# A cross-attention and sign-weight block on eight cores: sign weights loaded last, eight value-output pairs held, a new order of steps

### What does this kernel compute?

```python
x = x + tanh(g_xattn[0]) * attention(layernorm(x), ctx, ctx, mask, wq, wk, wv, wo)   # x (4, 512, 1024), ctx (4, 64, 1024)
x = x + tanh(g_ffn[0]) * ffn(layernorm(x), weight, bias, gate_w, in_scale, out_scale)

def attention(query, key, value, mask, wq, wk, wv, wo):      # 32 query heads, 8 key heads, 128 per head
    q, k, v = rope(query @ wq), rope(key @ wk), value @ wv
    attn = softmax(q @ k.T / sqrt(128) + mask)               # 64 keys
    return (attn @ v).reshape(...) @ wo

def ffn(x, weight, bias, gate_w, in_scale, out_scale):       # 8 experts
    routing = softmax(x @ gate_w.T)
    return x * (routing @ in_scale) @ sign(weight).T * (routing @ out_scale) + bias
```

### What was edited?

The room in SBUF is dealt out anew: `w_sign` lies where the split query weights were (`w_hi`, `w_lo`), so its writing waits for the last query product instead of the last scores; `xs_hi` and `xs_lo` get tiles of their own, and `x1n_t` lies in `rows` instead of `w_raw`. Eight pairs of value-output products are held instead of six. The tokens `x` are read again in two loads that are waited for one by one, tile 1 ahead of the first sign weights and tile 0 ahead of the last pair's value-output weights, where both stood ahead of pair 13. The order of steps is new, and with it the order of the stream; the estimates that the list scheduler uses are altered a little.

```diff
-VW_BUFS = 6
+VW_BUFS = 8
...
 ORDER_OF_WORK = """
-    W0.19 X0 X1 k0 v0 q0.0 v1 q0.1 q1.0 q1.1 k1 q2.0 k2 k3 k4 k5 q2.1 k6 q3.0 k7 q3.1 q4.0 KF v2 q4.1 q5.0 q5.1 q6.0 v3 v4 v5 S0 v6 U0 q6.1
-    S1 q7.0 U1 v7 q7.1 T0 q8.0 q8.1 q9.0 S2 q9.1 q10.0 T1 q10.1 U2 VF q11.0 q11.1 S3 o0.0 T2 q12.0 o0.1 U3 o1.0 q12.1 S4 o1.1 o2.0 T3 o2.1
-    U4 o3.0 q13.0 o3.1 S5 T4 q13.1 q14.0 q14.1 U5 q15.0 q15.1 o4.0 o4.1 S6 T5 o5.0 U6 PV0.0 o5.1 S7 o6.0 T6 s0 o6.1 U7 PV0.1 PV0.2 PV0.3
-    o7.0 s1 T7 o7.1 PV0.4 PV1.0 PV1.1 PV0.5 s2 o8.0 PV0.6 PV1.2 PV1.3 o8.1 PV0.7 PV1.4 PV0.8 o9.0 o9.1 s3 o10.0 PV1.5 PV1.6 PV1.7 o10.1
-    o11.0 o11.1 o12.0 PV0.9 PV0.10 s4 PV0.11 o12.1 s5 o13.0 PV1.8 PV1.9 o13.1 s6 o14.0 o14.1 o15.0 PV0.12 o15.1 PV0.13 PV0.14 PV0.15 PV1.10
-    PV1.11 PV1.12 PV1.13 PV1.14 PV1.15 Y0 s7 L0 R0 Y1 I0 O0 L1 F0.0.0 R1 F0.0.1 I1 F0.1.0 O1 F0.1.1 F1.0.0 F1.0.1 F1.1.0 F1.1.1
+    W0.19 X0 k0 X1 q0.0 v0 k1 q0.1 q1.0 k2 q1.1 q2.0 q2.1 k3 k4 k5 k6 q3.0 k7 q3.1 KF q4.0 q4.1 q5.0 v1 q5.1 v2 v3 S0 q6.0 U0 q6.1 q7.0 S1
+    v4 T0 v5 v6 U1 v7 q7.1 q8.0 S2 q8.1 VF T1 U2 q9.0 q9.1 o0.0 q10.0 o0.1 T2 S3 o1.0 U3 q10.1 o1.1 q11.0 T3 S4 q11.1 q12.0 q12.1 U4 o2.0
+    q13.0 q13.1 o2.1 S5 o3.0 o3.1 U5 T4 q14.0 q14.1 o4.0 q15.0 S6 q15.1 o4.1 o5.0 U6 T5 PV0.0 PV0.1 o5.1 S7 PV0.2 U7 T6 PV0.3 o6.0 o6.1
+    PV0.4 o7.0 T7 o7.1 o8.0 o8.1 PV1.0 o9.0 o9.1 PV0.5 PV0.6 s0 PV0.7 PV1.1 o10.0 o10.1 o11.0 PV1.2 PV0.8 s1 PV1.3 o11.1 o12.0 PV1.4 PV0.9
+    o12.1 PV1.5 s2 PV0.10 PV0.11 o13.0 PV1.6 o13.1 o14.0 PV0.12 PV0.13 o14.1 s3 o15.0 o15.1 s4 PV1.7 PV1.8 s5 PV0.14 PV0.15 PV1.9 PV1.10
+    PV1.11 PV1.12 s6 s7 Y0 PV1.13 PV1.14 L0 PV1.15 R0 I0 O0 Y1 F0.0.0 L1 F0.0.1 R1 F0.1.0 I1 F0.1.1 O1 F1.0.0 F1.0.1 F1.1.0 F1.1.1
 """
...
+X_BEFORE = {("o", PAIRS - 1, 0): 0, ("s", 0): 1}
...
-    w_hi, w_lo = (sb(name, [P, SPLIT, WIDTH], F32R) for name in ("w_hi", "w_lo"))
...
     queries = ExitStack()
+    w_hi, w_lo = (sb(name, [P, SPLIT, WIDTH], F32R, queries) for name in ("w_hi", "w_lo"))
...
-    late_vw = [[sb(f"vw_{part}{i}", [P, D], F32R, late) for i in range(EARLY_VW, VW_BUFS)] for part in ("hi", "lo")]
-    vw_hi, vw_lo = vw_hi + late_vw[0], vw_lo + late_vw[1]
-    w_sign = sb("w_sign", [P, KT, D], F32R, late)
...
+    w_sign = sb("w_sign", [P, KT, D], F32R)
+    for i in range(EARLY_VW, VW_BUFS):
+        vw_hi.append(sb(f"vw_hi{i}", [P, D], F32R))
+        vw_lo.append(sb(f"vw_lo{i}", [P, D], F32R))
...
-    x1n_t = [w_raw[:, t].rearrange("p (k t) -> p k t", t=P) for t in range(NT)]
+    x1n_t = [rows[:, t].rearrange("p (k t) -> p k t", t=P) for t in range(NT)]
...
-            if step == ("o", PAIRS - 3, 0):
-
+            if step in X_BEFORE:
+
+                t = X_BEFORE[step]
                 sp.wait_ge(t_done, GROUPS)
-                for t in range(NT):
-                    sp.dma_start(x[:, t], a["x"][tile_cols(t), :]).then_inc(x_back, 16)
+                sp.dma_start(x[:, t], a["x"][tile_cols(t), :]).then_inc(x_back[t], 16)
             load(step)
...
-            act.wait_ge(s_done, GROUPS)
+            act.wait_ge(half_done, finished(("q", PAIRS - 1, 1)))
             nc.scalar.activation(w_sign[:, k], raw_of(("s", k)), ACT.Sign).then_inc(sign_ready, 1)
...
+            elif p == EARLY_VW + 2:
+
+                act.wait_ge(s_done, GROUPS)
```

More of the change, by code:

```diff
@@ L77 @@
 SPLIT_AT = {step: n for n, step in enumerate(SPLITS)}
-PE_US = {"W": 0.107, "X": 0.9, "q": 2.57, "k": 0.86, "v": 0.86, "KF": 1.75, "VF": 0.9, "S": 1.3, "U": 0.45, "T": 0.45, "o": 0.86, "s": 0.0, "PV": 1.28,
+PE_US = {"W": 0.107, "X": 0.9, "q": 2.62, "k": 0.87, "v": 0.87, "KF": 1.75, "VF": 0.9, "S": 1.3, "U": 0.45, "T": 0.45, "o": 0.87, "s": 0.0, "PV": 1.28,
          "Y": 0.9, "L": 1.6, "R": 0.15, "I": 0.85, "O": 0.6, "F": 1.71}
 TABLES_BEFORE, SMALL_BEFORE = 8, 20
+X_BEFORE = {("o", PAIRS - 1, 0): 0, ("s", 0): 1}
 PATIENCE_US = 0.13
@@ L85 @@
 SIGNAL_US = 0.2
-LOAD_US, LANDING_US = 1.75, 2.0
+LOAD_US, LANDING_US = 2.0, 2.0
 def engine_orders():
@@ L116, in engine_orders @@
                 before = name
+        if step in X_BEFORE:
+            task(("x_back", X_BEFORE[step]), "sp", LOAD_US, [before, ("T", GROUPS - 1)])
+            before = ("x_back", X_BEFORE[step])
         free = []
@@ L123, in engine_orders @@
         if step[0] == "s":
-            task(("sign", step[1]), "act", 0.95, [before, ("S", GROUPS - 1)])
+            task(("sign", step[1]), "act", 0.95, [before, ("q", PAIRS - 1, 1)])
             continue
@@ L205, in engine_orders @@
         p, n = s // NH, s % NH
-        free = [("PV", t, p - VW_BUFS) for t in range(NT)] if p >= VW_BUFS else [ahead(("q", PAIRS - 1, 1), p >= EARLY_VW)]
+        free = [("PV", t, p - VW_BUFS) for t in range(NT)] if p >= VW_BUFS else [ahead(("q", PAIRS - 1, 1), p >= EARLY_VW), ahead(("S", GROUPS - 1), p >= EARLY_VW + 2)]
         task(("vw_high", s), "act", 0.6, [("o", p, n)] + free)
@@ L217, in engine_orders @@
     for t in range(NT):
-        task(("add_attention", t), "dve", 1.3, [("PV", t, PAIRS - 1), ("gates",)])
+        task(("add_attention", t), "dve", 1.3, [("PV", t, PAIRS - 1), ("gates",), ("x_back", t)])
         task(("statistics", 1, t), "dve", 1.9, [("add_attention", t)])
@@ L232, in engine_orders @@
             task(("scaled_low", t, j), "dve", 0.6, [("scaled_high", t, j)])
-        task(("copy_out_scales", t), "act", 1.0, [("O", t)])
+        task(("copy_out_scales", t), "act", 1.0, [("O", t), ("sign", KT - 1)])
         task(("with_bias", t), "pool", 2.4, [("normalise", 1, t), ("gate_bias",)])
@@ L264, in lag @@
             return 0.0
-        return LANDING_US if one == "sp" else SIGNAL_US
+        return LANDING_US if one == "sp" else 0.35 if one == "pe" else SIGNAL_US
     windows = [[0.0, False]]
@@ L363, in build @@
     queries.close()
-    late = ctx
-    late_vw = [[sb(f"vw_{part}{i}", [P, D], F32R, late) for i in range(EARLY_VW, VW_BUFS)] for part in ("hi", "lo")]
-    vw_hi, vw_lo = vw_hi + late_vw[0], vw_lo + late_vw[1]
-    w_sign = sb("w_sign", [P, KT, D], F32R, late)
-    scale_stack = sb("scale_stack", [P, 2, D], F32R, late)
-    x = sb("x", [P, NT, D], stack=late)
-    x1n_t = [w_raw[:, t].rearrange("p (k t) -> p k t", t=P) for t in range(NT)]
+    w_sign = sb("w_sign", [P, KT, D], F32R)
+    for i in range(EARLY_VW, VW_BUFS):
+        vw_hi.append(sb(f"vw_hi{i}", [P, D], F32R))
+        vw_lo.append(sb(f"vw_lo{i}", [P, D], F32R))
+    scale_stack = sb("scale_stack", [P, 2, D], F32R)
+    x = sb("x", [P, NT, D])
+    xs_hi, xs_lo = ([sb(f"xs_{part}{t}", [P, KT, P], F32R) for t in range(NT)] for part in ("hi", "lo"))
+    x1n_t = [rows[:, t].rearrange("p (k t) -> p k t", t=P) for t in range(NT)]
     y = [w_raw[:, NT + t] for t in range(NT)]
     bias = w_raw[:, 2 * NT]
-    xs_hi, xs_lo = ([part[:, t].rearrange("p (k t) -> p k t", t=P) for t in range(NT)] for part in (w_hi, w_lo))
     scale_raw = rows
@@ L402, in build @@
     bias_in = sem("bias_in")
-    x_back = sem("x_back")
+    x_back = [sem(f"x_back{t}") for t in range(NT)]
     ctx_in = sem("ctx_in")
@@ L853, in x1_turned @@
             act.wait_ge(x1t_done, t + 1)
-            if t == 0:
-                act.wait_ge(half_done, len(HALVES))
             nc.scalar.copy(x1n_t[t][:, 0:4, :], x1t_ps[t][0][:].rearrange("p (k t) -> p k t", k=4)).then_inc(x1n_t_act, 1)
@@ L879, in scaled_high @@
         def scaled_high(t, j):
-            if t == 0 and j == 0:
-                act.wait_ge(half_done, len(HALVES))
             act.wait_ge(xs_ready, 2 * t + j + 1)
@@ L886, in copy_out_scales @@
         def copy_out_scales(t):
+            if t == 0:
+                act.wait_ge(half_done, len(HALVES))
+                act.wait_ge(sign_ready, KT)
             for n in range(NH):
@@ L1073, in add_attention @@
             dve.wait_ge(gates_ready, 1)
-            dve.wait_ge(x_back, 16 * NT)
+            dve.wait_ge(x_back[t], 16)
             for n in range(NH):
@@ L1085, in x1_turned @@
             dve.wait_ge(x1t_done, t + 1)
-            if t == 0:
-                dve.wait_ge(half_done, len(HALVES))
             nc.vector.tensor_copy(x1n_t[t][:, 4:8, :], x1t_ps[t][1][:].rearrange("p (k t) -> p k t", k=4)).then_inc(x1n_t_dve, 1)
```

### What did one profiled run look like?

The page is one execution under the profiler, slowest core; times in us unless marked ns, Lnnn a source line. Parts: engine busy times, 40 slices in busy tenths (PEclk is TensorE's granted clock), DMA queues, the critical chain, the costliest instruction groups (busy, mean ns, idle before and its releaser), DMA issues.

```text
span 275.4 us, 4424 instructions; the slowest of 8 cores (263.1 to 275.4 us)
## 1 busy us (share of the span) xinstructions
PE 248.0 (90%) x1445; PEld 188.6 (68%) x1445; DVE 164.9 (60%) x254; ACT 94.7 (34%) x136; POOL 38.4 (14%) x33
## 2 busy tenths in 40 slices
PE   2657996999999999999999999999994989879993
PEld 2516973799868999986489846566551538769882
DVE  2537421769959999997988977462331135454433
ACT  0324203463227462433762154451242340013210
POOL 5200030210011121221202110200000000440110
PEclk9956999999999999999999999999999799975899
DMA  6868778996678884527899477683589922000022
GB/s 178 279 208 261 185 246 283 252 280 239 154 193 268 177 281 154 155 92 209 245 271 322 145 211 238 218 228 99 183 275 323 282 83 76 1 4 0 0 76 76
DMA packets 16101, 51.30 MB, mean 186 GB/s; under 512 B 3104, under 2 KB 3488, under 8 KB 16032
## 3 DMA queue, kind: packets, MB, share of 16 engines
q1 hardware_dynamic: 15936, 50.96, 60.8%
q10 hardware_dynamic: 144, 0.07, 0.1%
HBM read 49.97 MB, written 1.05 MB: 185 GB/s over the span
## 4 chain that ended last, share of the span: by engine, by line
PE 80%; DMA 13%; DVE 3%; issue 1%; SPq 1%; ACT 1%; POOL 0%; DVEq 0%; ACTq 0%; POOLq 0%
PE bank L557 13%; DMA w_raw<-in_weights 13%; PE bank L558 12%; PE bank L559 12%; PE bank L663 10%; PE bank L682 5%; PE bank L683 5%; PE bank L686 5%; PE bank L598 4%; PE bank L746 3%; PE bank L747 3%; PE bank L640 2%; PE bank L649 1%; PE bank L707 1%; DVE w_lo L947 1%
## 5 line engine op out<-in xcount | busy, mean ns | idle before, releaser
L557 PE MATMUL bank<-x_hi,w_hi 128*128 128x256 f32 x256 | 74.8, 292 | 4.7 <-DVE w_lo L947 4.6
L558 PE MATMUL bank<-x_lo,w_hi 128*128 128x256 f32 x256 | 73.0, 285 | 0.0
L559 PE MATMUL bank<-x_hi,w_lo 128*128 128x256 f32 x256 | 72.9, 285 | 0.0
L557 PEld LDWEIGHTS bank<-x_hi,w_hi 128*128 128x128 f32 x256 | 49.6, 194 | 14.1 <-issue 14.0
L947 DVE TENSOR_TENSOR w_lo<-w_raw,w_hi 128x1024 fp32r<-128x1024 f32 x32 | 42.0, 1322 | 18.1 <-ACT w_hi L773 17.9
L558 PEld LDWEIGHTS bank<-x_lo,w_hi 128*128 128x128 f32 x256 | 49.7, 194 | 0.1
L559 PEld LDWEIGHTS bank<-x_hi,w_lo 128*128 128x128 f32 x256 | 49.6, 194 | 0.0
L773 ACT CAST w_hi<-w_raw 128x1024 fp32r<-128x1024 f32 x32 | 33.4, 1048 | 43.7 <-DMA w_raw<-in_weights 34.2
L1054 DVE TENSOR_TENSOR vw_lo<-bank,vw_hi 128x512 fp32r<-128x512 f32 x32 | 21.5, 685 | 33.2 <-ACT vw_hi L842 33.2
L909 POOL TENSOR_TENSOR q_lo<-by_cos,q_hi 128x512 fp32r<-128x512 f32 x16 | 22.6, 1414 | 129.1 <-ACT q_hi L822 129.1
L663 PE MATMUL bank<-w_raw,values 128*64 128x512 f32 x128 | 33.1, 616 | 4.9 <-DMA w_raw<-in_weights 4.9
(11 more groups left out here) (100 smaller groups left out, 280.3 us busy)
## 6 DMA issues: line engine op xcount, KB each, us to landing
w_raw<-in_weights SPq DMA_DIRECT2D x88, 512.0 KB, 6.4
rows<-in_x SPq DMA_DIRECT2D x2, 512.0 KB, 4.9
x<-in_x SPq DMA_DIRECT2D x2, 512.0 KB, 7.5
out_y<-w_raw SPq DMA_DIRECT2D x4, 256.0 KB, 2.2
w_raw<-in_bias SPq DMA_DIRECT2D x1, 512.0 KB, 3.3
rows<-in_scales SPq DMA_DIRECT2D x1, 384.0 KB, 9.5
context<-in_ctx_t SPq DMA_DIRECT2D x1, 256.0 KB, 12.8
cos_sin_q<-in_cos_sin_q SPq DMA_DIRECT2D x1, 256.0 KB, 5.6
```

The lines of the kernel that those rows point to most:

```text
L557: pe.matmul(acc, hi, rhs_hi, start=first, stop=False)
L558: pe.matmul(acc, hi, rhs_lo, start=False, stop=False)
L559: return pe.matmul(acc, lo, rhs_hi, start=False, stop=last)
```

### How fast was the old version?

| | before |
|---|---|
| median of 3 runs (lowest to highest) | 276.88 us (275.22 to 277.71) |
| profiled execution, its time and its span | 276.76 us, 275.4 us |
| spans of the eight cores | 263.1 to 275.4 us |
| TensorE products (PE) busy | 248.0 us, 90% |
| TensorE weight loads (PEld) busy | 188.6 us, 68% |
| VectorE (DVE), ScalarE (ACT), GpSimd (POOL) busy | 164.9, 94.7, 38.4 us |
| HBM read | 49.97 MB |
| share of the chain that ended last: PE, DMA, DVE | 80%, 13%, 3% |

### Did it help?

The kernel now needs 2.8% less time.

The changed kernel takes 268.49 us (median of 4 runs, 267.80 to 268.89) against 276.82 us (275.22 to 277.71) of the kernel before, 8.3 us less by these medians. The ratio is 0.9723, with a 95% interval of 0.9681 to 0.9765: 2.8% faster. Ratios here are of fast executions alone, without those in which the cores of one die run at a lower granted clock, and differ a little from the quotient of two medians. Its profiled execution took 267.80 us; the eight cores' spans are 261.6 to 266.2 us, where they were 263.1 to 275.4 us.

A forecast was written before the change was run, and what follows sets the result against it. TensorE was taken to set the end wherever it is fed, so only its holes could shrink. Gains of 5 us late, 1 at the start and 1 in the tail gave 276.9 - 7 = 269.9, about 270 us, range 264.5 to 274.5.

The forecast's parts named there:

- a wait for weights late in the kernel: At 208 us TensorE lacks weights; sign loads ahead of the last ones fall from seven to four; 5 us counted.
- the wait and the slow clock behind it: From 208 us, waits of 4.9 us and slow products of 1.2 and 0.4 us make 6.5 us; 5 counted.
- holding eight pairs instead of six: Late in the kernel, value products run ahead and free buffers sooner; part of the 5 us, without its own size.
- The start term: At the start, the first query weights move from third to second place; the load ahead is worth 1.9 us, 1 counted.
- The tail term: After the last probability product, waits and half-speed work shrink as tile 0's transposes and logits move ahead; 1 us counted.

### Why was the prediction right on the whole, and which steps missed?

The forecast was 270.0 us (264.5 to 274.5); 268.5 us were measured. It had three terms: 5 us for a wait for weights late in the kernel, 1 us at the start, 1 us in the tail. The first held in size and in its main mechanism, the second failed, the third had the right sign for the slowest core; that the total came this close is in part luck, as what the start did not give was made up elsewhere.

**The main cause is the order of the weight stream late in the kernel.** The kernel before loads seven of its eight blocks of sign weights, 512 KB each, and reads the 1 MB of tokens again, in the same queue ahead of the last value-output weights. TensorE needs the latter at once and the signs only after the last probability product. From 209 us it stood still for 3.5 us in the slowest core (the forecast's 208 us is the start of the step ahead of the wait), then ran products at half clock (granted clock 0.50 from 214 to 216 us). In the eight cores this wait was 2.3 to 5.1 us. After the change no core waits for value-output weights, and the middle stretch, from the first to the last probability product, takes 71.4 to 71.5 us in every core, where it took 72.8 to 75.8 us without the two steps, worth 3.0 us, that it now also holds. With three more sign blocks again ahead of the last value-output weights in the changed kernel, and only their Sign operations moved with them, the ratio to the kernel before rose from 0.9723 to 0.9899: 1.8 of the 2.8 points. With three sign blocks put last in the kernel before, and almost nothing else moved, it fell to 0.9820, again 1.8 points, about 4.9 us. Forecast and mechanism agree on this term.

**The size of that term, from the wait and the slow clock behind it, held, a little low.** The forecast counted 5 of 6.5 us. With the same steps in it as before (the changed kernel with its last steps put back) the middle stretch fell from 74.7 to 68.4 us, 6.3 us in the mean of the cores, whose spans fell by 6.6 us. The sign loads put forward give back 2.6 us of that mean, and 5.7 in the slowest core of that run. In the kernel before, signs put last alone bring the stretch to 70.1 us. These are single executions on several chips: the kernel with the old order and eight held pairs had 73.1 us on another chip, so a microsecond or two of such differences is not sure. What the new order of value products and probability products adds to the order of the loads was not taken apart.

**One reason given for it fell: that holding eight pairs instead of six lets buffers come free sooner.** The kernel before with eight held pairs and the new layout, but its own orders, took 0.9998 of its time (0.9972 to 1.0024), and the load that TensorE waits for was issued 40.0 us after the first probability product, as with six pairs (changed kernel: 29.0 us). TensorE runs its steps in the written order and waited for transfers, not for a held pair's room; more room shortened nothing with the old order. What eight pairs allow is the new order, which puts value products of pair 8 ahead of the first probability product of the second tile: by the kernel's waits, with six pairs the one would wait for the other for good.

**The forecast also overlooked the token reload.** It stood right ahead of pair 13's weights, the very ones of the 3.5 us wait. Read ahead of pair 9 in the kernel before, it alone brought the ratio to 0.9859. In the changed kernel, put back ahead of pair 13, it costs nothing measurable (0.9738): the stream gets there at 190 us instead of 201.7. So the two are no sum; both are bytes ahead of the same weights, and with either out of the way the queue catches up.

**The start term, 1 us, was wrong.** The step said that the first query weights, second in the stream instead of third, let TensorE start by up to 1.9 us earlier. It started the first query product at 22.57 us in the slowest core instead of 22.28, and in the mean of the cores at 21.4 instead of 21.6. Over the runs there is no gain either: 20.8 to 21.6 us in the five kernels with the old order at the start, 21.2 to 21.9 us in the five with the new one, again in the mean of the cores. The new order also puts a key product between the two transposes of the tokens. That product waited 3.2 us for its weights, the second transpose came behind it, and the query product then waited 2.2 us for the tokens' low part instead of the weights' low part.

**The tail term had the right sign and was too small for the cores that set the time.** The forecast counted 1 us, as waits and slow work filled less longer gaps. The gaps did grow (4.3 us of waits instead of 2.9 in the slowest cores), but the gain came from the clock. With the old order of the last steps put back in the changed kernel the ratio was 0.9875 (0.9815 to 0.9935) against 0.9723, 1.5 points or about 4 us; in the mean of the cores the tail grew by 2.1 us more than the two steps that went back into it. The second tile's logits then took 3.2 us in that mean instead of 1.9, and 10.5 of the 64 signed products ran at half clock instead of 4.5. In the new order these logits come behind the first eight signed products. In the slowest core the granted clock was 0.50 from 240 to 245 us, where the signed products start, and 0.97 from 245 to 250 us, where the logits stand. The page "TensorE: Matmul & The Clock Gate" of the Trainium skill, section "What's actually happening", says that the throttled state is the default and that activity releases it; the trace agrees: after the last wait signed products start 0.43 us apart, later ones 0.23 us. That in-scale and out-scale products run ahead of the fall of the clock in five of eight cores brings nothing, as the wait behind them is longer by as much.

Measured against the kernel before, the tail gained nothing in the mean of the cores: 34.9 us less the 3.0 us of the two steps, against 32.0. There four cores had the clock back in time (tail 32.7 to 33.4 us) and four had not (36.2 to 37.1). The gain is on the latter, among them the slowest core.

The undone signs (1.8 points) and the undone tail (1.5 points) come to 3.3 points against 2.8 in all. Within the intervals the ratios leave nothing over. In the stages' means the two come to 2.6 + 2.1 = 4.7 us of 6.6, and the rest was not taken apart.

### What carries over to other kernels?

Sort a shared load queue by when each load is needed, and ask of every late wait which bytes stand ahead of the load in the same queue: anything that no one needs yet goes behind it, or into a stretch in which the queue is half idle (0.55 busy here at 180 to 200 us). The larger set of buffers brought nothing here with an order of work that did not run ahead into it. Where the tail has unavoidable gaps, put long thin steps behind the dense products that follow the gap (here logits: 3.42 us at half clock, 1.85 at full). When a scheduler derives other engines' orders from the one that is edited, keep these orders fixed in an experiment, or look at what it moved.

### What did the runs show of the hardware that was not expected?

The tail of the kernel before, the same steps in each core, took 32.7 to 33.4 us on four cores and 36.2 to 37.1 us on the other four. On the first four the signed products started at full clock (first one 0.47 or 0.48 us), on the others at half clock (0.77 us, and a granted clock of 0.54 from 252 to 258 us in the slowest core, against 1.00 in the four). The slowest core sets the time, so a clock that some cores get back late is a cost of its own. What decides which cores get it back late stays open. In the new order all eight start the signed products at half clock (0.77 or 0.78 us), and the tail still takes only 31.5 to 32.8 us, with two more steps taken out of it.

With sign loads put early in the changed kernel, one core's queue moved 358 GB/s and another's 365 GB/s over 10 us while all eight cores loaded. The page "DMA: Bandwidth & Descriptors" of the Trainium skill, section "Where 436 GB/s comes from", puts the limit of a core from HBM at about 358 GB/s; the trace agrees to within 2%.

Twice an edit also moved VectorE's work by way of the scheduler, and that changed the time: with sign loads put forward the ratio was 0.9965 with a recomputed schedule and 0.9899 with the changed kernel's, and with eight pairs in the old order 1.0128 and 0.9998.
